# One signal of TensorE a step, and its addresses of a step packed in one word

### What does this kernel compute?

```python
h = x @ W; deg = segment_sum(ones, dst)
msgs = h[src] * (deg_inv_sqrt[src] * deg_inv_sqrt[dst])[:, None]
x = layernorm(x + segment_sum(msgs, dst))
for l in range(3):                                # 8 heads of 32
    Q, K, V = (typed_transform(x, w[l], node_type) for w in (W_Q, W_K, W_V))
    kt = typed_transform(K[src], W_E[l], edge_type)
    scores = sum(Q[dst] * kt, -1) / sqrt(32) * mu[l].T[edge_type]
    e = exp(scores - segment_max(scores, dst)[dst])
    w = e / (segment_sum(e, dst)[dst] + 1e-10)
    x = layernorm(x + segment_sum(V[src] * w, dst) @ Wo[l] + bo[l])
    x = layernorm(x + gelu(x @ w1[l] + b1[l]) @ w2[l] + b2[l])
```

### What was edited?

TensorE's words of a step in attention (two query rows of 11 bits each, four banks of 2 bits each) become one word, loaded once in 16 duos, 16 words at a time; shifts and masks in TensorE's registers take them apart. In the GCN one word holds the banks of two duos, and 8 words are loaded once in 16 duos. The signals `q_ready` and `summed` of attention become one, `stepped`, given after the query products of the step; `hot_turned` of the GCN goes, and its readers wait for `summed`. VectorE packs the words in `index_tiles`.

```diff
@@ sizes
-WORDS = 3 * LOT
+WORDS = 2 * LOT
+QUERY_BITS, BANK_BITS, EIGHT = 11, 2, 3
+BANKS_AT = 2 * QUERY_BITS
+BANK_WORDS = 9
+DUO_BITS = 4 * BANK_BITS
+STEP_WORDS = PAIRS + RING
+def query_row(nc, word, j):
+    if j == 0:
+        at = (word & QUERY_MASK) << EIGHT
+    else:
+        at = (word >> (QUERY_BITS - EIGHT)) & (QUERY_MASK << EIGHT)
...
+def sum_bank(nc, word, at):
+    moved = word >> (at - BANK_WORDS) if at > BANK_WORDS else word << (BANK_WORDS - at)
+    return nc.s_assert_within((moved & (BANK_MASK << BANK_WORDS)) + SUM_BANK * 512, SUM_BANK * 512, SUM_TOP,
...
@@ index_tiles, vector
+                def four_banks():
+                    v.scalar_tensor_tensor(out=own_two, in0=of_duos(own, 1), scalar=float(1 << BANK_BITS), in1=of_duos(own, 0),
+                                           op0=ALU.mult, op1=ALU.add)
+                    then(v.scalar_tensor_tensor(out=next_two, ...))
+                    then(v.scalar_tensor_tensor(out=four, ...))
...
-                table(g.gcn_tab, GCN_LOTS, GCN_WORDS, 32, 0, 0, own, 512, first_bank)
-                table(g.gcn_tab, GCN_LOTS, GCN_WORDS, 32, LOT, 0, following, 512, first_bank)
+                four_banks()
+                v.scalar_tensor_tensor(out=g.gcn_tab[PE, 0:PAIRS // 2], in0=by_two[:, :, 1], scalar=float(1 << DUO_BITS),
+                                       in1=by_two[:, :, 0], op0=ALU.mult, op1=ALU.add)
...
-                table(g.tab, LOTS, WORDS, 32, 0, 2 * LAG_Q, wrow, UROW, 2 * UROW)
-                table(g.tab, LOTS, WORDS, 32, LOT, 2 * LAG_SUM, own, 512, first_bank)
-                table(g.tab, LOTS, WORDS, 32, 2 * LOT, 2 * LAG_SUM, following, 512, first_bank)
+                four_banks()
...
+                v.memset(two_rows, 0)
+                then(v.memset(shifted, 0))
+                then(v.scalar_tensor_tensor(out=own_two, in0=of_duos(wrow, 1), scalar=float(1 << QUERY_BITS), in1=of_duos(wrow, 0),
+                                            op0=ALU.mult, op1=ALU.add))
+                v.tensor_scalar(two_rows[:, LAG_Q:LAG_Q + PAIRS], own_two, ...)
+                then(v.tensor_scalar(shifted[:, LAG_SUM:LAG_SUM + PAIRS], four, float(1 << BANKS_AT), None, ALU.mult))
+                v.tensor_tensor(g.tab[PE, 0:STEP_WORDS], two_rows, shifted, ALU.bitwise_or)
@@ gcn_edges, tensor
-                        if k % LOT_DUOS == 0:
-                            words = load_words(nc, g.gcn_tab[32:33], PE_ENGINE,
-                                               4 * GCN_WORDS * i + (k // LOT_DUOS) * GCN_WORDS, [SUM_TOP] * 2 * LOT)
-                        at = [flat[:, bass.ds(words[2 * (k % LOT_DUOS) + j], D)] for j in range(2)]
-                        after = [flat[:, bass.ds(words[LOT + 2 * (k % LOT_DUOS) + j], D)] for j in range(2)]
+                        if k == 0:
+                            words = load_words(nc, g.gcn_tab[32:33], PE_ENGINE, RING // 2 * i, [TWO_DUOS_TOP] * (RING // 2))
+                        at, after = ([flat[:, bass.ds(sum_bank(nc, words[k // 2], k % 2 * DUO_BITS + (2 * which + j) * BANK_BITS), D)]
+                                      for j in range(2)] for which in range(2))
...
-                        tr.then_inc(hot_turned, 1)
@@ gcn_edges, vector
-                    need(v, hot_turned, n - RING + 1)
...
-                    v.wait_ge(hot_turned, RING * i + k + 1)
+                    v.wait_ge(summed, RING * i + k + 1)
@@ attention_edges
+        def need_summed(eng, duos):
...
+            eng.wait_ge(stepped, duos + LAG_SUM - LAG_Q)
@@ attention_edges, scalar
-                    need(act, summed, t)
-                    need_apart(act, evacuated, t)
+                    need_summed(act, n + j)
+                    need_apart(act, evacuated, 2 * n + j)
...
-                        need(act, summed, 2 * (n - HRING + 1))
+                        need_summed(act, n - HRING + 1)
...
-                        need(act, q_ready, n - HRING + 1)
+                        need(act, stepped, n - HRING + 1)
@@ attention_edges, tensor
-                    if k % LOT_DUOS == 0:
-                        words[:] = block_words(32, PE_ENGINE, i, k, PE_TOPS)
+                    if k == 0:
+                        words[:] = load_words(nc, g.tab[32:33], PE_ENGINE, RING * i, [STEP_TOP] * RING)
...
-                        own = [flat[:, bass.ds(words[LOT + w + j], UROW)] for j in range(2)]
-                        following = [flat[:, bass.ds(words[2 * LOT + w + j], UROW)] for j in range(2)]
+                        own, following = ([flat[:, bass.ds(sum_bank(nc, words[k], BANKS_AT + (2 * which + j) * BANK_BITS), UROW)]
+                                           for j in range(2)] for which in range(2))
...
-                            t.matmul(own[j], hot[:, slot % HRING, j, :], wv[:, slot % WRING, j, :],
-                                     start=False, stop=True, skip_group_check=True).then_inc(summed, 1)
+                            mm = t.matmul(own[j], hot[:, slot % HRING, j, :], wv[:, slot % WRING, j, :],
+                                          start=False, stop=True, skip_group_check=True)
+                            if j == 1 and not at(LAG_Q):
+                                mm.then_inc(stepped, 1)
...
-                        q_rows = [g.sums[:, bass.ds(words[w + j], D)] for j in range(2)]
+                        q_rows = [g.sums[:, bass.ds(query_row(nc, words[k], j), D)] for j in range(2)]
...
-                        mm.then_inc(q_ready, 1)
+                        mm.then_inc(stepped, 1)
@@ attention_edges, vector
-                        v.wait_ge(q_ready, n + 1)
+                        v.wait_ge(stepped, n + 1)
...
-                        need(v, summed, 2 * (n - WRING + 1))
+                        need_summed(v, n - WRING + 1)
```

More of the change, by code:

```diff
@@ L60 @@
 GCN_LOTS = 2 * 54
+QUERY_BITS, BANK_BITS, EIGHT = 11, 2, 3
+QUERY_MASK, BANK_MASK = (1 << QUERY_BITS) - 1, (1 << BANK_BITS) - 1
+BANKS_AT = 2 * QUERY_BITS
+BANK_WORDS = 9
+DUO_BITS = 4 * BANK_BITS
+STEP_WORDS = PAIRS + RING
 PROJ = 2 + EDGE_TYPES
@@ L105 @@
 EVAC_TOPS = [SUM_TOP] * LOT + [ROW_TOP] * LOT
-PE_TOPS = [ROW_TOP] * LOT + [SUM_TOP] * 2 * LOT
+STEP_TOP = (1 << (BANKS_AT + DUO_BITS)) - 1
+TWO_DUOS_TOP = (1 << 2 * DUO_BITS) - 1
+def query_row(nc, word, j):
[3 more added lines that the diff above has]
+        at = (word >> (QUERY_BITS - EIGHT)) & (QUERY_MASK << EIGHT)
+    return nc.s_assert_within(at, 0, ROW_TOP, skip_runtime_bounds_check_because=IN_RANGE)
+def sum_bank(nc, word, at):
+    moved = word >> (at - BANK_WORDS) if at > BANK_WORDS else word << (BANK_WORDS - at)
+    return nc.s_assert_within((moved & (BANK_MASK << BANK_WORDS)) + SUM_BANK * 512, SUM_BANK * 512, SUM_TOP,
+                              skip_runtime_bounds_check_because=IN_RANGE)
 RSQRT_SIGNALS = 11
@@ L658, in _, with of_duos @@
                 own, following, previous = bank_row[:, OWN], bank_row[:, NEXT], bank_row[:, LAST]
+                PE = slice(32, 33)
+                own_two, next_two, four = (rows[:].rearrange("p c e -> p (c e)")[PE, 0:PAIRS] for rows in (spare, valid, place))
+                def of_duos(row, j):
+                    return row[PE, 0:NT].rearrange("p (n j) -> p n j", j=2)[:, :, j]
+                def four_banks():
+                    v.scalar_tensor_tensor(out=own_two, in0=of_duos(own, 1), scalar=float(1 << BANK_BITS), in1=of_duos(own, 0),
+                                           op0=ALU.mult, op1=ALU.add)
+                    then(v.scalar_tensor_tensor(out=next_two, in0=of_duos(following, 1), scalar=float(1 << BANK_BITS),
+                                                in1=of_duos(following, 0), op0=ALU.mult, op1=ALU.add))
+                    then(v.scalar_tensor_tensor(out=four, in0=next_two, scalar=float(1 << 2 * BANK_BITS), in1=own_two,
+                                                op0=ALU.mult, op1=ALU.add))
                 banks(wrow[:])
-                table(g.gcn_tab, GCN_LOTS, GCN_WORDS, 32, 0, 0, own, 512, first_bank)
-                table(g.gcn_tab, GCN_LOTS, GCN_WORDS, 32, LOT, 0, following, 512, first_bank)
+                four_banks()
+                by_two = four.rearrange("p (m j) -> p m j", j=2)
+                v.scalar_tensor_tensor(out=g.gcn_tab[PE, 0:PAIRS // 2], in0=by_two[:, :, 1], scalar=float(1 << DUO_BITS),
+                                       in1=by_two[:, :, 0], op0=ALU.mult, op1=ALU.add)
                 table(g.gcn_tab, GCN_LOTS, GCN_WORDS, 64, 0, GCN_EVAC, previous, 512, first_bank)
@@ L666, in _ @@
                 banks(stretch)
-                table(g.tab, LOTS, WORDS, 32, 0, 2 * LAG_Q, wrow, UROW, 2 * UROW)
-                table(g.tab, LOTS, WORDS, 32, LOT, 2 * LAG_SUM, own, 512, first_bank)
-                table(g.tab, LOTS, WORDS, 32, 2 * LOT, 2 * LAG_SUM, following, 512, first_bank)
+                four_banks()
+                two_rows, shifted = (pack[:].rearrange("p c e -> p (c e)")[PE, k * STEP_WORDS:(k + 1) * STEP_WORDS].bitcast(I32)
```

(44 more changed lines are left out.)

### What does the profiler show before the change?

One profiled execution on the slowest core, in us unless ns is written; L12 is line 12 of the kernel. 1 busy time (PEld: TensorE's weight loads), 2 busy tenths in 40 slices (PEclk: granted clock), 3 DMA queues, 4 the chain that ended last, 5 costly groups with the idle time before them and its releaser, 6 DMA issues. The chain is left out here.

```text
span 6881.2 us, 132378 instructions
## 1 busy us (share of the span) xinstructions
PE 5521.6 (80%) x28202; PEld 4244.4 (62%) x28203; DVE 4598.5 (67%) x11941; ACT 3391.2 (49%) x10991; POOL 4032.6 (59%) x3905
## 2 busy tenths in 40 slices
PE   1466666687888887998888888889898888888997
PEld 1344444486666665887766666678786666666883
DVE  6533333346888887775588888867547888887775
ACT  6333333444666666222466666632245666664223
POOL 0477777546777775333677777723257777774330
PEclk9899999999999999999999999999999999999995
DMA  2344444488777776013877777710188777773003
GB/s 96 116 139 140 140 139 142 149 260 264 234 236 235 231 235 186 28 30 107 289 233 234 236 234 234 233 40 30 32 286 248 234 237 233 236 236 100 31 29 117
DMA packets 594892, 1185.42 MB, mean 172 GB/s; under 512 B 87560, under 2 KB 354016, under 8 KB 594640
## 3 DMA queue, kind: packets, MB, share of 16 engines
q0 software_dynamic: 239984, 774.78, 38.8%
q1 hardware_dynamic: 327087, 389.19, 17.1%
q10 hardware_dynamic: 27696, 20.06, 1.0%
HBM read 979.58 MB, written 210.56 MB: 173 GB/s over the span
## 5 line engine op out<-in xcount | busy, mean ns | idle before, releaser
L1603 POOL DMA_INDIRECT at_kv<-kv_table,at_stage x2496 | 2495.5, 1000 | 816.6 <-issue 580.7
L1700 PE MATMUL ps<-at_wv,at_hot 128*128 128x264 f32 x4992 | 1566.6, 409 | 505.8 <-DVE at_wv L1800 466.6
L1619 ACT COPY sums<-ps x2499 | 947.2, 379 | 1003.8 <-PE ps L1700 995.7
L1700 PEld LDWEIGHTS ps<-at_wv,at_hot 128*128 128x128 f32 x4992 | 777.6, 191 | 928.4 <-DVE at_wv L1800 718.0
L1713 PE MATMUL ps<-sums,at_hot_t 128*128 x4992 | 1315.3, 387 | 27.1 <-DVE at_prod L1782 16.6
L1782 DVE TENSOR_TENSOR at_prod<-ps,at_kv 128x512 f32<-128x512 f32 x1248 | 857.1, 687 | 591.5 <-DMA at_kv<-kv_table,at_stage 555.9
L1713 PEld LDWEIGHTS ps<-sums,at_hot_t 128*128 128x128 f32 x4992 | 874.0, 195 | 261.0 <-issue 21.9
L776 POOL DMA_INDIRECT gc_rows<-x_scaled,gc_stage x832 | 809.3, 973 | 269.7 <-issue 238.9
L1823 DVE TENSOR_REDUCE at_score<-at_prod 128x16 f32<-128x512 f32 x1248 | 844.5, 677 | 0.9
L1800 DVE TENSOR_TENSOR at_wv<-at_kv,at_weight 128x462 f32<-128x462 f32 x1248 | 785.4, 630 | 9.9 <-PE ps L1700 5.4
L838 PE MATMUL ps<-gc_rows,gc_hot 128*128 128x256 f32 x1664 | 541.6, 421 | 297.9 <-DMA gc_rows<-x_scaled,gc_stage 295.8
(11 more groups left out here) (332 smaller groups left out, 7403.8 us busy)
## 6 DMA issues: line engine op xcount, KB each, us to landing
kv_table<-pj_v SPq DMA_DIRECT2D x147, 396.0 KB, 3.5
kv_table<-pj_k SPq DMA_DIRECT2D x147, 384.0 KB, 2.8
at_hot_t<-hot_columns SPq DMA_DIRECT2D x156, 256.0 KB, 4.3
at_kv<-kv_table,at_stage POOLq DMA_INDIRECT x2496, 3.9
at_hot<-hot_rows SPq DMA_DIRECT2D x156, 256.0 KB
at_rec<-block_records SPq DMA_DIRECT2D x156, 226.0 KB
an_x<-x_state SPq DMA_DIRECT2D x75, 256.0 KB, 2.8
x_state<-an_out SPq DMA_DIRECT2D x75, 256.0 KB, 2.2
```

Of the source, the lines that this page charges most:

```text
L1603: nc.gpsimd.indirect_dma_start(kv[:, 2 * k + j, :], None, g.tab_d.rearrange("t n c -> (t n) c"), bass.IndirectOffsetOnAxis(index, 0)).then ...
L1619: act.copy(dest, source).then_inc(evacuated, 1)
L1700: t.matmul(own[j], hot[:, slot % HRING, j, :], wv[:, slot % WRING, j, :], start=False, stop=True, skip_group_check=True).then_inc(summed, 1)
```

### What were the times without the change?

| What | Value |
|---|---|
| time, median of 3 runs (range) | 6873.95 us (6871.6 to 6882.16) |
| time of the profiled execution / its span | 6882.94 us / 6881.2 us |
| busy, share of the span: PE (matmul) | 5521.6 us, 80% |
| DVE (VectorE) | 4598.5 us, 67% |
| POOL (GpSimd) | 4032.6 us, 59% |
| ACT (ScalarE) | 3391.2 us, 49% |
| L1603, gathers of attention, x2496 | busy 2495.5 us, mean 1000 ns; idle before them 816.6 us |
| L1700, sums of attention, x4992 | mean 409 ns; idle before them 505.8 us |
| L776, gathers of the GCN, x832 | busy 809.3 us; idle before them 269.7 us |

### What was expected?

GpSimd's gathers were taken to bound the kernel, TensorE close behind. Savings of 15 us in attention, 5 us in the GCN and 9 us at the drains, against 4 us preparation, gave -25 us: 6850 us, between 6795 and 6920.

### Faster or slower?

Slower: a run takes 5.5% more time than it did.

The changed kernel takes 7255.24 us (median of 8 runs, 7246.88 to 7260.55) against 6874.7 us of the kernel before (8 runs): 1.0552 times as long, 95% interval 1.054 to 1.0563, 380 us more.

The account below looks back on a forecast made before the run.

Parts of the forecast that it names:

- GpSimd's gathers set the pace at 2.65 us a duo: Attention: 2,496 gathers, busy 2495.5 us after 816.6 us idle, make 2.65 us a duo; TensorE's unheld step takes 2.08 us.
- about 1 us later for the evacuations: Attention: the signal now comes after the query products, about 1 us later for the evacuations; no cost was given.
- Address arithmetic as the strongest way to a slower kernel: TensorE in attention: shifts, masks, additions not hidden, 0.5 us a duo; 2.70 us against 2.65, 62 us more, 6936 us.
- The gain of 25 us from fewer word loads: Net sum: 15 us in attention, 5 us in the GCN, 9 us at the last steps' drain, against 4 us preparation.
- the 1.28 and 0.81 us: TensorE's idle times in attention at steps that begin with a new load of words, every fourth step.
- Preparation, 4 us more: A few more small VectorE operations in the preparation, some 4 us against the gain.

### Why was the prediction wrong?

The cause, as the runs show it: the change made one signal, `stepped`, of two, and gives it after the query products of a step, and ScalarE's evacuations (its copies of a summed bank to SBUF) wait for it. TensorE may clear the next bank only once these are done, so it waits for a copy of ScalarE that could not begin before the query products of the step before had ended: 1,360 of 2,505 clears waited so, 404.3 us, and none in the kernel before. With only the evacuations on the late signal the kernel took 7252.82 us, as the changed one (7255.24 us); with only the other readers on it, 6885.79 us; the kernel before took 6874.7 us. The late signal alone makes 257 of the 380 us (7130.34 us); the rest comes when the address arithmetic of the packed words stands behind the held clears.

Point by point:

- *That GpSimd's gathers set the pace at 2.65 us a duo, with TensorE close behind, was right for the kernel before.* It is why so small a stretch counts: a free step of TensorE took 2.08 us, and 2.83 us after the change, plus the softmax products. That is more than 2.65: TensorE and the evacuations it waits for took over the pace (2.94 us a duo).
- *The step that failed: the signal "about 1 us later for the evacuations" was named and priced at nothing.* Before, the first evacuation of a step waited for the first sum of TensorE's step before, and was done 1.10 us ahead of the load of the clear that needed it; that slack was less than the delay. It started 1.26 us ahead of the next step's sums. In the changed kernel it starts 0.12 us after them (1851.04 and 1851.16 in the trace), so 1.4 us later and not 1, takes 0.38 us, and the second follows 0.58 us behind the first. With it a loop closed that was open before: query products, two evacuations, second clear, addresses of the next query products, query products, 2.83 us a turn. The late signal put alone into the kernel before cost 257 us. The slack of the old order was there to be read: in its trace the evacuation began beside or before the query products, and no clear waited for it.
- *Address arithmetic as the strongest way to a slower kernel, 0.5 us exposed a duo, 62 us in all.* Gaps of that kind are in the trace of a held step, 0.44 us more ahead of the query products and 0.28 us more ahead of the sums. But they are not there by themselves: packed words with the old signals took 6879.51 us against 6873.37, ratio 1.0005 (0.9995 to 1.0014), and a step of 2.05 us. Our reading is that the instructions are covered as long as TensorE's instruction stream runs ahead of its matmuls, and that a clear that waits for another engine ends that, so that what stands behind it is paid. No row shows the stream itself, and the reading is not complete: with the query addresses ahead of the sums, gaps of 0.78 and 0.65 us put down to issue stand before the sums' weight loads also beside clears that show no wait. Of the 380 us, 117 come only from the two together, and moving the four query instructions ahead of the sums brought 133 us back. The price named for this case, 62 us, was too small; the time that it gave, 6936 us, lay outside the stated range, which ended at 6920.
- *The gain of 25 us from fewer word loads was not there.* With the signals as before and one load in 16 duos instead of four, PE's idle time before the sums was 501.3 us, against 505.8 us, and the gaps put down to VectorE's weighing, of which the 1.28 and 0.81 us are two, numbered 488, against 479 before. So they were not the price of the loads: TensorE was faster than the gathers and had to wait somewhere. In the GCN the gaps before the transposes that are put down to issue fell from 77.7 to 37.1 us, but all idle time before them was 79.7 us and had been 78.9; the rest is now put down to VectorE. The loads do have a price where TensorE sets the pace: with the late signal and a load every four duos, 173 gaps of 1.40 us each stood before the sums' weight loads.
- *Preparation, 4 us more:* from the end of VectorE's degree loop to the staging of the first gather it was 54.3 us (194.59 to 248.92) and is 57.3 us (186.61 to 243.95), 3 us more. The term was right, and too small to matter.

A rule of the Trainium skill stands beside this. "TensorE: Matmul & The Clock Gate", section "The cost: per-tile semaphore tail", says of matmuls packed as tiles into one array that their increments serialise and that one on the last matmul suffices, as matmuls end in order. The sums here are not packed, and no run measures the increments themselves. One signal a duo at its second sum in place of one at each sum brought no time: 6887.36 us against 6879.51 us, where the kernel before took 6873.37 us. The clock is no cause: its mean was 0.966 in the run with the late signal alone, which was 257 us slower, and 0.956 before.

What stays open: no run moved the register instructions ahead of the sums alone. In the step shown their 0.28 us are not on the loop, as they pass while the evacuations run, for which the clears wait.

### What carries over to other kernels?

When signals are merged, list for every reader how long ago the old signal came before the reader's result was needed, and compare that with the distance of the new one: what counted here was the slack of the loop that the new signal closed (query products, evacuations, clear, next query products), not the number of signals. Merge a signal onto the earliest instruction that is sound, and keep the one that frees a buffer apart from the ones that follow later. Keep address arithmetic out of the stretch between a wait on another engine and the work that the loop needs next: four register instructions there cost 0.37 us in the held step shown (0.53 to 0.16), and moving them ahead of the wait took 133 us off the kernel.

### What did the runs show of the hardware?

- TensorE's register instructions are not free, but can be fully covered. Four of them between a held clear and the next weight load took the gap from 0.16 to 0.53 us. With no held clear and all shifts, masks and additions of a step in place, the step stayed at 2.05 us (2.08 before), and the kernel at 1.0005 times its time.
- Two costs need not add up: 257 us for the late signal and 6 us for the packed words, the latter within the noise, were 380 us together.
- The releaser in a row is inferred: 673 gaps before the query products, 190.9 us, were put down to a cast of ScalarE, and in a held step the gap closed when four register instructions were moved, though the cast had not ended. The register instructions have no rows of their own.
